# Chunk 1's values scaled in the attention, the router weights split behind the first norm, and normed tiles turned one by one

## The chip, the cores and the metric

The kernel runs on one core of a Trainium2 chip. The metric is the device time in microseconds of one execution; the median of three runs stands for the kernel. The core has TensorE (matrix products; its weight loads are listed apart as PEld), VectorE (DVE), ScalarE (ACT), GpSimd (POOL) and SyncE (SP), which here issues nearly all DMAs. Each engine works through its own instructions in order, and waits on semaphores that other engines and DMAs raise.

## The reference

One transformer block on x of 4 x 2048 x 256, in float32, with a layer norm behind each half:

```python
x = layernorm(x + attention(x))      # 16 heads of 16, each taken to 32 latent values, rotary, causal
x = layernorm(x + experts(x))        # router: relu(x @ rw1 + rb1) @ rw2 + rb2, the top 2 of 8 experts
```

The attention takes q, k and v of each head to 32 values, rotates q and k, takes q through one more 32 x 32 layer, and does a causal softmax over 2048 keys. The result is taken back to 16 values a head and through a 256 x 256 output layer. The router has a hidden layer of 1024. Each expert (256 to 1024 to 256, relu) takes at most 1024 tokens; the two results of a token are added with softmax weights.

## The kernel before

The program runs in five stages, each a block that all engines begin and end together: `project_heads`, `attend`, `mix_and_route`, `experts` and `normalize`. Tokens go in 16 chunks of 512 (four tiles of 128 rows each).

In `attend`, TensorE does three kinds of product in an order that a planner writes out beforehand: maximum units (scores whose only use is the row maximum, reduced by VectorE from four PSUM banks), scores (ScalarE takes their exponential) and weighings (probabilities by values). A unit on the diagonal is reduced at line 1095 by an instruction that adds a mask, keeps the maximum, and also writes the masked scores into `edge_sum`, which nothing reads; it has four buffers (`MAXB`). Ahead of it a bare semaphore instruction stands at line 1093. There are 640 such units. The raw result of 64 chunks (a group of four heads by 512 tokens) goes to HBM by `store_y`; it also holds the sums by which it must be divided.

Some of the next stage's data is brought in by the attention. On SP, `first_rows` loads the sums of chunks 0 and 1, the values of chunk 0 into `kept.yk`, the tokens of chunk 0 and the router weights. VectorE's `first_recips` takes the sums' reciprocals for both chunks, SP stores them (`first_recips`) and loads them back spread over 128 partitions for chunk 0 (`spread_recips`, into `kept.rk`), and when VectorE has reduced its last unit, `scale_first` multiplies `kept.yk` by `kept.rk` (line 1129).

In `mix_and_route`, each chunk goes through these steps:
- scaling (line 1534, VectorE): values by divisors, into `yt`; for chunk 0 the attention has done it;
- `mix` (line 1407, TensorE): the output layer, in two halves of two tiles each;
- `moments_of` (VectorE): z = mix plus x (line 1549, in two halves), its statistics and moments; with ScalarE's `deviation` the scale and shift of the norm;
- `norm` (line 1488, ScalarE): four normed tiles into `x1`;
- `turn_x1` (line 1394, TensorE): the tiles are transposed, two column halves `k` of four tiles each, behind one wait for all four tiles (`x1_done`);
- ScalarE's high part (line 1497) and VectorE's low part (line 1524) of the turned tiles: products in float32 are made of high and low parts;
- `router` (line 1419), eight blocks of six products, each followed by ScalarE's relu; the second layer (line 1428), ScalarE's copy of it (line 1507), the logits (line 1436), then VectorE's choice of experts, the positions, and GpSimd's scatter.

The steps of successive chunks interleave. At the head of the stage TensorE is asked for `mix` of chunk 0, `mix` of chunk 1, and then step 0 (turning chunk 0, router of chunk 0, and so on). VectorE's list at the head is: a memset, the low part of the router weights `rw1_low` (line 1645, which needs ScalarE's high part, line 1510), `moments_of` of chunk 0 with the scaling of chunk 1 between its two halves (line 1551), and the wait for the constants; ScalarE waits for the same constants ahead of step 0. SP's list at the head is: values, tokens and divisors of chunk 1 (`load(1)`, `load_divisors(1)`), the sums of the next chunks, seven constant loads (line 1313), the last sums, and then chunk 2's data, for which it waits for the mix and z of chunk 0.

Of the kernel before, what the change touches and what calls it, by code (L numbers as in the profile page):

```python
# [64 lines left out]
class Carried:  # L65
# [21 lines left out]
    def open_rows(self, nc, ctx):  # L87
        s = Scope(nc, ctx, "kept", side="right")
        self.yk = s.sb("yk", [P, KC, CH])
        self.rk = s.sb("rk", [P, KC, CH])  # L90
        self.xr = s.sb("xr", [P, TT, C])
        self.sums = s.sb("sums", [P, EARLY * H * CH // P])
        self.rw1 = s.sb("rw1", [P, KC, HID])
        self.y_raw = s.sb("y_raw", [P, 2, CH])
# [713 lines left out]
def attend(nc, a, d, kept, first):  # L808
# [10 lines left out]
    with ExitStack() as ctx:  # L819
# [4 lines left out]
        v_st = sb("v_st", [P, 2, NC, TT, HG * L])  # L824
        probs = sb("probs", [P, PROBS, HG, CH])
        edge = first.edge
        edge_sum = sb("edge_sum", [P, MAXB, CH])
        empty_rows = sb("empty_rows", [P, 8, ROW])
        empty_ids = sb("empty_ids", [P, 8])
        partial_max = sb("partial_max", [P, 2, HG * TT, NC])  # L830
# [42 lines left out]
        def _(sp):  # L873
# [31 lines left out]
            def first_rows():  # L905

                for i in range(2):
                    sp.wait_ge(y_out[i], 16 * G * NC // 2)
                load_sums(sp, d, slice(0, EARLY), kept.sums[:], kept.sums_in[0])
                load_values(sp, d, 0, kept.yk, kept.rows_in[0])  # L910
                sp.dma_start(kept.xr[:], x_src[0]).then_inc(kept.rows_in[0], 16)
                sp.dma_start(kept.rw1[:], a["rw1"].rearrange("(k p) n -> p k n", p=P)).then_inc(kept.rw1_in, 16)

# [39 lines left out]
                    load_next += 1  # L953
            for n in range(put_next, CHUNKS):
                put_shift(n)
            for n in range(store_next, CHUNKS):
                store_y(n)
            sp.wait_ge(disp_zeroed, 16 * EMPTY)
# [123 lines left out]
        def _(dve):  # L1082
            dve.wait_ge(kept.consts_in, 32)

            def reduce_unit(u):
                g, c, j, t, kb = MU[u]
                m = chunk_of(g, c)
                bank = max_ps[u % MAXB]
                dve.wait_ge(unit_scored, u + 1)
                if kb < c:  # L1090
                    nc.vector.tensor_reduce(partial_max[:, m % 2, j * TT + t, kb:kb + 1], bank[:], AX.X, ALU.max).then_inc(unit_reduced, 1)  # L1091
                else:
                    dve.sem_inc(kept.due, 1)
                    for head, tile, at, end in unit_parts(u):
                        last = nc.vector.tensor_tensor_reduce(  # L1095
                            out=edge_sum[:, u % MAXB, at:end], in0=bank[:, at:end], in1=edge[:, CH - end + at:CH], scale=1.0,
                            scalar=LEAST, op0=ALU.add, op1=ALU.max, accum_out=partial_max[:, m % 2, head * TT + tile, kb:kb + 1])
                    last.then_inc(unit_reduced, 1)

# [21 lines left out]
                dve.wait_ge(kept.sums_in[0], 16)  # L1121
                nc.vector.reciprocal(kept.sums[:], kept.sums[:]).then_inc(kept.recip_done, 1)

            def scale_first():

                dve.wait_ge(kept.rows_in[0], 48)
                dve.wait_ge(kept.recip_in[0], 16 * KC)
                for k in range(KC):
                    nc.vector.tensor_tensor(kept.yk[:, k], kept.yk[:, k], kept.rk[:, k], ALU.mult).then_inc(kept.y_scaled, 1)

            for u in range(NU + 4):
                if u < NU:
# [5 lines left out]
                    combine_max(UNITS_THROUGH.index(u + 1))  # L1138
                if u + 1 == UNITS_THROUGH[chunk_of(SLOTS - 1, 0)]:
                    first_recips()  # L1140
            scale_first()


EPS = 1e-5
# [4 lines left out]
def mix_and_route(nc, a, d, kept, early):  # L1149
# [8 lines left out]
    with ExitStack() as ctx:  # L1158
# [11 lines left out]
        ones_b = sb("ones_b", [P, P], BF16)  # L1170
        rev = sb("rev", [P, E])
        ident, w_out, b_out = kept.ident, kept.w_out, kept.b_out
        yk = [kept.yk[:], sb("yk", [P, KC, CH])[:]]
        rk = [kept.rk[:], sb("rk", [P, KC, CH])[:]]
        sums = [sb(f"sums{i}", [(batch.stop - batch.start) * H, CH]) for i, batch in enumerate(BATCHES)]
        xr = [kept.xr[:], sb("xr", [P, TT, C])[:]]
# [103 lines left out]
        def ready(engine, signal, value):  # L1280

            if value > 0:
                engine.wait_ge(signal, value)

        @block.sync
        def _(sp):
# [18 lines left out]
                buf = c[1] % ROUND  # L1305
                sp.dma_start(z_rows[chunk], x1[:, buf, :, 0:C]).then_inc(x1_out[buf], 16)

            load(1)
            load_divisors(1)
            stored_y(3 * G)  # L1310
            load_sums(sp, d, BATCHES[0], sums[0][:], sums_in[0])
            for dst, src in loads:
# [12 lines left out]
            def step(c):  # L1325
                chunk = {k: c[0] * ROUND + (c[1] + k) for k in (1, 3)}
                if not is_last(c, 3):

                    ready(sp, y_scaled, count(c, KC, 2 * KC))
                    ready(sp, biased, count(c, 1, 2))  # L1330
                    load(chunk[3])
                    if chunk[3] == BATCHES[1].start:
                        ready(sp, recips_out, 48)
                    load_divisors(chunk[3])
                if c[1] == 1:
                    store_batch(1)
                if not is_last(c, 1):
                    store(after(c, 1), chunk[1])
                if not is_first(c):

                    done = after(c, -1)
                    ready(sp, scattered[done[1] % ROUND], count(done, 16 * 2 * TT, 16 * 2 * TT, bufs=ROUND))
                    sp.sem_inc(rows_free, 1)
# [43 lines left out]
        @block.tensor  # L1387
        def _(pe):
            def turn_x1(c):
                ready(pe, x1_done, count(c, TT, TT))  # L1390
                for k in range(KC):
                    ready(pe, x1t_split, count(c, KC, k + 1 - KC))
                    for t in range(TT):
                        last = nc.tensor.transpose(xt_ps[k][:, t * P:(t + 1) * P],
                                                   x1[:, c[1] % ROUND, t, k * P:(k + 1) * P], ident[:])
                    last.then_inc(x1_turned, 1)

            def mix(c):

                ready(pe, y_scaled, count(c, KC, KC))  # L1400
                y = kept.yk if is_first(c) else yt
                for i in range(2):
                    if not is_first(c):
                        ready(pe, z_done, count(c, 2, i - 1))
                    for t in range(2):
                        for k in range(KC):
                            last = nc.tensor.matmul(mix_ps[i][:, t, :], y[:, k, (2 * i + t) * P:(2 * i + t + 1) * P],
                                                    w_out[:, k], start=(k == 0), stop=(k == KC - 1))
                    last.then_inc(mixed, 1)
# [109 lines left out]
        def _(dve):  # L1519
# [21 lines left out]
            def moments_of(c):  # L1541
                sub = c[1] % SUBS
                for i in range(2):
                    ready(dve, mixed, count(c, 2, i + 1))
                    ready(dve, biased, count(c, 1, 1))
                    if c[1] >= SUBS:
                        ready(dve, x1_done, count(c, TT, TT - TT * SUBS))
                    x = kept.xr if is_first(c) else xb[:, sub]
                    nc.vector.tensor_tensor(z[:, sub, 2 * i:2 * i + 2], mix_ps[i][:], x[:, 2 * i:2 * i + 2],
                                            ALU.add).then_inc(z_done, 1)  # L1550
                    if is_first(c) and i == 0:
                        scale_y((0, 1))
                for t in range(TT):
                    if t % 2 == 0:
                        ready(dve, z_done, count(c, 2, t // 2 + 1))
# [85 lines left out]
                    scale_y(after(c, 2))  # L1641

            nc.vector.memset(rw2[:, :, E:L], 0.0).then_inc(prepared, 1)
            ready(dve, rw1_split, 1)
            nc.vector.tensor_tensor(rw1_low[:], rw1[:], rw1_high[:].bitcast(F32), ALU.subtract).then_inc(prepared, 1)
            moments_of((0, 0))
            ready(dve, set_up, SET_UP)
            ready(dve, consts_in, 16 * len(loads))
            nc.vector.tensor_copy(before[:], before_f[:]).then_inc(prepared, 1)
# [491 lines left out]
```

## Time and profile before

| | |
|---|---|
| median of three runs (lowest to highest) | 2834.35 us (2833.57 to 2836.03) |
| the profiled execution's own time | 2832.26 us |
| its span, first to last instruction | 2830.2 us |
| mean granted TensorE clock | 0.975 |
| busy: TensorE, its weight loads | 2698.1 us (95%), 1866.2 us (66%) |
| busy: VectorE, ScalarE, GpSimd | 2090.3 us (74%), 1786.0 us (63%), 761.2 us (27%) |

The profile is of one execution, and its span is 2.06 us shorter than that execution's time. Times in it count from the first instruction. Matmuls are pipelined, so a busy TensorE is not TensorE at its peak. The mix stage begins at 2049.4 us. A granted clock of 1.00 is 2.4 GHz, 0.50 is 1.2 GHz.

### The profile page before, as it was taken

The numbers are of one execution on the slowest core, as the hardware profiler recorded it, in microseconds if no ns is written. First come the engines' busy times: TensorE is split into PE (matmuls) and PEld (weight loads), VectorE is DVE, ScalarE is ACT, GpSimd is POOL, SyncE is SP. The second block draws the span as 40 slices with busy tenths as digits, with TensorE's granted clock in tenths as the row PEclk, the third lists the DMA queues.
The fourth block names the chain that finished last, engine by engine and source line by source line (L and its number), as shares of the span: only waits on it lengthen the run. The fifth ranks groups of instructions, "written<-read, shape, count | busy, mean of one in ns | idle before, by whom it ended". The sixth has DMA issues, their size and how long they took to land. (4 is left out here: it accounts for less than half of the span.)

```text
span 2830.2 us, 46886 instructions
## 1 busy us (share of the span) xinstructions
PE 2698.1 (95%) x16154; PEld 1866.2 (66%) x16154; DVE 2090.3 (74%) x5500; ACT 1786.0 (63%) x3322; POOL 761.2 (27%) x721
## 2 busy tenths in 40 slices
PE   8999989999999999999999999999889996999991
PEld 7888845666655566666665566555467774999991
DVE  7888879888887888888888888887255553545444
ACT  5666626677777777776777766777644443655554
POOL 7888820100100110110010010011125553222222
PEclk9999979999999999999999999999999997999995
DMA  7878863243432432533433233341074432343317
GB/s 231 279 266 284 282 158 87 65 111 82 113 98 76 109 92 57 132 83 90 103 97 90 71 91 90 92 98 43 10 226 153 130 105 78 77 103 85 72 23 245
DMA packets 241853, 337.91 MB, mean 119 GB/s; under 512 B 37986, under 2 KB 125195, under 8 KB 240336
## 3 DMA queue, kind: packets, MB, share of 16 engines
q1 hardware_dynamic: 223952, 311.72, 38.6%
q0 software_dynamic: 17664, 23.19, 4.1%
q8 instruction: 129, 2.11, 0.3%
q14 instruction: 108, 0.88, 0.1%
HBM read 191.47 MB, written 152.86 MB: 122 GB/s over the span
## 5 line engine op out<-in xcount | busy, mean ns | idle before, releaser
L1044 ACT ACTIVATE att_probs<-att_score_bank 128x512 f32<-128x512 f32 (+1 forms) x2240 | 1126.7, 596 | 459.2 <-PE att_score_bank L987 449.3
L1091 DVE TENSOR_REDUCE att_partial_max<-att_max_bank 128x1 f32<-128x512 f32 x1536 | 979.8, 682 | 174.5 <-PE att_max_bank L973 172.8
L987 PE MATMUL att_score_bank<-att_q_st,att_k_st 98*128 98x512 f32 (+3 forms) x1792 | 578.6, 381 | 7.8 <-DMA att_q_st<-att_max_rows 6.0
L973 PE MATMUL att_max_bank<-att_k_st,att_q_st 96*128 96x512 f32 (+3 forms) x1792 | 569.1, 373 | 1.6 <-DVE att_partial_max L1091 0.8
L1073 POOL TENSOR_SCALAR_AFFINE_SELECT att_probs<-att_probs 128x512 f32<-128x512 f32 x256 | 162.6, 637 | 1496.2 <-ACT att_probs L1044 1496.1
L1004 PE MATMUL att_acc_bank<-att_probs,att_v_st 128*32 128x512 f32 (+3 forms) x5120 | 528.2, 536 | 0.0
L1095 DVE CUSTOM_DVE_ANT_0 att_edge_sum<-att_max_bank,first_edge 128x256 f32<-128x256 f32 (+3 forms) x1024 | 459.5, 483 | 65.5 <-PE att_max_bank L973 64.7
L987 PEld LDWEIGHTS att_score_bank<-att_q_st,att_k_st 98*128 98x128 f32 x1792 | 319.4, 189 | 165.6 <-ACT att_probs L1044 82.2
L973 PEld LDWEIGHTS att_max_bank<-att_k_st,att_q_st 96*128 96x128 f32 x1792 | 329.3, 190 | 134.4 <-DVE att_partial_max L1091 52.6
L1004 PEld LDWEIGHTS att_acc_bank<-att_probs,att_v_st 128*32 128x32 f32 x5120 | 136.2, 109 | 248.0 <-issue 141.0
L288 POOL TENSOR_TENSOR proj_op_low<-proj_turned,proj_op_high 128x512 fp32r<-128x512 f32 x192 | 244.8, 1299 | 45.6 <-ACT proj_op_high L448 43.3
L1860 ACT ACTIVATE exp_hid_high<-exp_hid_bank,exp_b 128x512 fp32r<-128x512 f32 x128 | 88.3, 690 | 157.7 <-PE exp_hid_bank L1802 147.7
L1769 POOL DMA_INDIRECT z_rows<-exp_eo,exp_row_ids x64 | 108.5, 1695 | 287.4 <-DVE exp_eo L1922 241.5
L973 PE MATMUL att_max_bank<-first_k,att_q_st 96*128 96x512 f32 (+3 forms) x432 | 169.1, 413 | 6.7 <-DMA att_v_st<-v_tokens 6.0
L1500 ACT ACTIVATE mix_hid<-mix_hid_bank,mix_rb 128x512 f32<-128x512 f32 x128 | 87.9, 686 | 135.5 <-PE mix_hid_bank L1419 135.5
L1366 POOL DMA_INDIRECT dispatched<-mix_x,mix_scatter_idx x128 | 129.2, 1010 | 146.6 <-DVE mix_x L1627 110.9
L448 ACT ACTIVATE proj_op_high<-proj_turned 128x512 fp32r<-128x512 f32 x192 | 121.3, 632 | 67.5 <-DVE proj_turned L517 65.8
L987 PE MATMUL att_score_bank<-att_q_st,first_k 98*128 98x512 f32 (+3 forms) x432 | 150.6, 398 | 0.0
L1933 DVE TENSOR_TENSOR exp_hid_low<-exp_hid,exp_hid_high 128x512 fp32r<-128x512 f32 x128 | 88.6, 692 | 83.8 <-ACT exp_hid L1863 83.8
L1819 PE MATMUL exp_eo_bank<-exp_w_high,exp_hid_high 128*128 128x256 f32 x512 | 146.1, 285 | 0.0
L1819 PE MATMUL exp_eo_bank<-exp_w_high,exp_hid_low 128*128 128x256 f32 x512 | 144.9, 283 | 0.0
L1819 PE MATMUL exp_eo_bank<-exp_w_low,exp_hid_high 128*128 128x256 f32 x512 | 144.9, 283 | 0.0
(239 smaller groups left out, 4228.2 us busy)
## 6 DMA issues: line engine op xcount, KB each, us to landing
qk_parts<-proj_parts SPq DMA_DIRECT2D x64, 1024.0 KB, 5.2
att_k_st<-qk_parts SPq DMA_DIRECT2D x168, 256.0 KB, 6.6
att_q_st<-qk_parts SPq DMA_DIRECT2D x159, 256.0 KB, 4.6
v_tokens<-proj_v_tok SPq DMA_DIRECT2D x64, 256.0 KB, 4.6
att_v_st<-v_tokens SPq DMA_DIRECT2D x64, 256.0 KB, 7.5
y_heads<-kept_y_raw SPq DMA_DIRECT2D x64, 256.0 KB, 2.3
exp_w<-in_ew SPq DMA_DIRECT2D x16, 1024.0 KB, 8.4
first_q<-qk_parts SPq DMA_DIRECT2D x33, 256.0 KB, 4.5
```

The costliest lines, as they stand in the source:

```text
L288: nc.gpsimd.tensor_tensor(op_low[:, c % OPS, i], turned[:, c % 2, i], op_high[:, c % OPS, i].bitcast(F32), ALU.subtract).then_inc(lows_don ...
L448: nc.scalar.activation(op_high[:, c % OPS, i], turned[:, c % 2, i], ACT.Copy).then_inc(highs_done, 1)
L973: last = nc.tensor.matmul(max_ps[u % MAXB][:, at:end], q_tile(n)[0:3 * L, head, tile * P:(tile + 1) * P], k_tile(g, kb)[0:3 * L, head, 0:e ...
L987: last = nc.tensor.matmul(score_ps[h % SCOREB][:, i * (CH - q0):(i + 1) * (CH - q0)], k_tile(g, kt // TT)[:, j + i, (kt % TT) * P:(kt % TT ...
L1004: last = nc.tensor.matmul(acc[j * L:(j + 1) * L, q0:CH], v_st[:, g % 2, kt // TT, kt % TT, j * L:(j + 1) * L], probs[:, k % PROBS, j, q0:C ...
L1044: nc.scalar.activation(probs[:, k % PROBS, j:j + heads, q0:CH], score_ps[h % SCOREB][:, 0:heads * (CH - q0)].rearrange("p (j n) -> p j n", ...
L1073: nc.gpsimd.affine_select(out=block_probs, in_=block_probs, pattern=[[0, HG], [1, P]], compare_op=ALU.is_ge, fill=zero, base=0, channel_mu ...
L1091: nc.vector.tensor_reduce(partial_max[:, m % 2, j * TT + t, kb:kb + 1], bank[:], AX.X, ALU.max).then_inc(unit_reduced, 1)
L1095: last = nc.vector.tensor_tensor_reduce(out=edge_sum[:, u % MAXB, at:end], in0=bank[:, at:end], in1=edge[:, CH - end + at:CH], scale=1.0, ...
L1366: pool.indirect_dma_start(d["disp"], bass.IndirectOffsetOnAxis(ap=scatter_idx[:, c[1] % SUBS, kt:kt + 1], axis=0), x1[:, c[1] % ROUND, kt ...
L1769: pool.indirect_dma_start(d["z"], bass.IndirectOffsetOnAxis(ap=row_ids[:, q % RING, t:t + 1], axis=0), eo[:, q % 2, t, :], None, compute_o ...
L1819: last = nc.tensor.matmul(eo_ps[i][:, t, :], x[:, m, part], w[:, sub, m], start=(m == 0 and n == 0), stop=(m == MC - 1 and n == 2))
```

## The change

Chunk 1's values get a kept buffer of their own (`yk1`); the attention loads them with those of chunk 0, loads chunk 1's divisors into `kept.rk` once chunk 0 has been scaled, and scales chunk 1 behind chunk 0. In the mix stage SP loads only the tokens of chunk 1 at the head; `mix` of chunk 1 reads `yk1`, and the loading of chunk 3, which goes into the same buffer, waits for it. The scaling between the halves of chunk 0's z is gone. VectorE does `moments_of` of chunk 0 ahead of `rw1_low`. `turn_x1` waits for each normed tile by itself. `edge_sum` has two buffers, and its instruction waits for the unit before the previous one.

```diff
@@ open_rows
         self.yk = s.sb("yk", [P, KC, CH])
+        self.yk1 = s.sb("yk1", [P, KC, CH])
@@ attend
-        edge_sum = sb("edge_sum", [P, MAXB, CH])
+        edge_sum = sb("edge_sum", [P, 2, CH])
@@ attend, first_rows (SP)
                 load_values(sp, d, 0, kept.yk, kept.rows_in[0])
+                load_values(sp, d, 1, kept.yk1, kept.rows_in[1])
@@ attend, SP, behind the loop over the score groups
             for n in range(put_next, CHUNKS):
                 put_shift(n)
+            sp.wait_ge(kept.y_scaled, KC)
+            load_recips(sp, d, 1, kept.rk, kept.recip_in[1])
             for n in range(store_next, CHUNKS):
                 store_y(n)
@@ attend, reduce_unit (VectorE)
                 else:
+                    if u >= 2:
+                        dve.wait_ge(unit_reduced, u - 1)
                     dve.sem_inc(kept.due, 1)
                     for head, tile, at, end in unit_parts(u):
                         last = nc.vector.tensor_tensor_reduce(
-                            out=edge_sum[:, u % MAXB, at:end], in0=bank[:, at:end], in1=edge[:, CH - end + at:CH], scale=1.0,
+                            out=edge_sum[:, u % 2, at:end], in0=bank[:, at:end], in1=edge[:, CH - end + at:CH], scale=1.0,
@@ attend, VectorE, at its end
-            scale_first()
+            scale_first(0, kept.yk, 48)
+            scale_first(1, kept.yk1, 32)
@@ mix_and_route
-        yk = [kept.yk[:], sb("yk", [P, KC, CH])[:]]
+        yk = [kept.yk[:], kept.yk1[:]]
@@ mix_and_route, SP at the head
-            load(1)
-            load_divisors(1)
+            sp.dma_start(xr[1], x_src[1]).then_inc(chunk_in[1], 16)
             stored_y(3 * G)
@@ mix_and_route, SP, step
+                    if is_first(c):
+                        ready(sp, mixed, 4)
                     ready(sp, y_scaled, count(c, KC, 2 * KC))
@@ turn_x1 (TensorE)
-                ready(pe, x1_done, count(c, TT, TT))
                 for k in range(KC):
                     ready(pe, x1t_split, count(c, KC, k + 1 - KC))
                     for t in range(TT):
+                        if k == 0:
+                            ready(pe, x1_done, count(c, TT, t + 1))
@@ mix (TensorE)
-                y = kept.yk if is_first(c) else yt
+                y = (kept.yk, kept.yk1)[c[1]] if c[1] < EARLY else yt
@@ moments_of (VectorE)
-                    if is_first(c) and i == 0:
-                        scale_y((0, 1))
@@ mix_and_route, VectorE at the head
             nc.vector.memset(rw2[:, :, E:L], 0.0).then_inc(prepared, 1)
+            moments_of((0, 0))
             ready(dve, rw1_split, 1)
             nc.vector.tensor_tensor(rw1_low[:], rw1[:], rw1_high[:].bitcast(F32), ALU.subtract).then_inc(prepared, 1)
-            moments_of((0, 0))
```

## Rows read from the trace of the kernel before

**Rows 1.** Busy by stretch: us, PE, PEld, DVE, ACT, POOL, clock, DMA, GB/s.
```profile
520.00:1000.00 480.00, 480.00 (x3017) 288.59 (x3015) 411.21 (x1139) 339.52 (x675) 48.31 (x76) 1.00 0.40 98
...
2049.00:2085.00 36.00, 25.52 (x121) 19.81 (x122) 16.66 (x35) 16.16 (x26) 5.15 (x6) 0.86 0.61 186
2085.00:2335.00 250.00, 249.61 (x1451) 190.61 (x1452) 138.46 (x565) 120.00 (x208) 132.63 (x114) 1.00 0.48 148
```

**Rows 2.** Timeline, mix stage's head: start, length, engine, line, operation [idle before].
```profile
2049.38 1.31 SPq L117 DMA_DIRECT2D mix_yk<-y_heads  x2
...
2049.42 3.69 PE L1407 MATMUL mix_mix_bank<-kept_w_out,kept_yk 128*128 128x256 f32 x16 [1.52 <-PEq L819]
...
2051.23 1.21 SPq L138 DMA_DIRECT2D mix_rk<-y_recips  x2
...
2051.35 2.29 DVE L1645 TENSOR_TENSOR mix_rw_low<-kept_rw,mix_rw_high 128x2048 fp32r<-128x2048 f32 x1 [1.63 <-ACT mix_rw_high L1510]
...
2053.95 3.03 SPq L1313 DMA_DIRECT2D mix_rb<-in_rb  x1
...
2059.24 0.43 SPq L1313 DMA_DIRECT2D mix_row_ids<-in_row_ids  x1
...
2060.10 1.29 DVE L1534 TENSOR_TENSOR mix_yt<-mix_yk,mix_rk 128x512 f32<-128x512 f32 x2 [5.86 <-DMA mix_rk<-y_recips]
2061.32 0.68 DVE L1549 TENSOR_TENSOR mix_z<-mix_mix_bank,kept_xr 128x512 f32<-128x512 f32 x1
...
2061.45 4.95 PE L1407 MATMUL mix_mix_bank<-kept_w_out,mix_yt 128*128 128x256 f32 x11 [8.33 <-DVE mix_yt L1534]
...
2064.41 2.08 ACT L1488 ACTIVATE mix_x<-mix_z,mix_shift,mix_rstd 128x256 f32<-128x256 f32 x4 [0.44 <-DVE mix_shift L1564]
```

**Rows 3.** Timeline, from the turning of chunk 0 to its router.
```profile
2067.10 1.01 PEld L1394 LDWEIGHTS mix_xt_bank<-kept_ident,mix_x 128*128 128x128 f32 x8
...
2068.01 1.08 ACT L1497 ACTIVATE mix_x1t_high<-mix_xt_bank 128x512 fp32r<-128x512 f32 x2 [1.53 <-PE mix_xt_bank L1394]
2068.64 1.29 DVE L1524 TENSOR_TENSOR mix_x1t_low<-mix_xt_bank,mix_x1t_high 128x512 fp32r<-128x512 f32 x2 [4.12 <-ACT mix_x1t_high L1497]
...
2070.08 0.47 PE L1419 MATMUL mix_hid_bank<-mix_x1t_high,mix_rw_high 128*128 128x512 f32 x1 [1.72 <-DVE mix_x1t_low L1524]
```

**Rows 4.** DMA issues of 2049 to 2075: KB each, us to landing.
```profile
mix_row_ids<-in_row_ids SPq DMA_DIRECT2D x1, 32.0 KB, 2.8
```

**Rows 5.** Busy by stretch (as rows 1), around gaps of TensorE.
```profile
2364.00:2365.80 1.80, 1.06 (x8) 0.97 (x8) 0.00 (x0) 0.60 (x1) 1.20 (x2) 1.00 0.02 2
2365.80:2368.90 3.10, 0.00 (x0) 0.00 (x0) 2.63 (x14) 0.00 (x0) 2.48 (x3) 0.62 0.06 14
...
2061.45:2066.10 4.65, 4.65 (x11) 3.75 (x12) 2.67 (x12) 1.99 (x5) 0.00 (x0) 0.50 0.35 109
2068.40:2070.08 1.68, 0.00 (x1) 0.03 (x1) 1.44 (x3) 0.70 (x2) 0.07 (x1) 1.00 0.79 276
```

**Rows 6.** Timeline, turning in a later chunk.
```profile
2194.91 1.08 ACT L1488 ACTIVATE mix_x<-mix_z,mix_shift,mix_rstd 128x256 f32<-128x256 f32 x2
...
2196.07 0.85 PEld L1394 LDWEIGHTS mix_xt_bank<-kept_ident,mix_x 128*128 128x128 f32 x8 [0.84 <-ACT mix_x L1488]
...
2196.21 0.60 ACT L1507 ACTIVATE mix_l<-mix_l_bank 128x512 f32<-128x512 f32 x1 [0.22 <-PE mix_l_bank L1428]
...
2196.89 0.97 PEld L1436 LDWEIGHTS mix_small_bank<-mix_fold,mix_l 128*128 128x128 f32 x8
```

**Rows 7.** Line 1283 (waits of the mix stage): count, ns min/median/max, first and last start.
```profile
L1283 PEldq EVENT_SEMAPHORE  x78: 51/51/51, 2054.3 to 2362.9; - x78
```

**Rows 8.** SP's waits from 1800 to 2110: us, times, longest.
```profile
SPq L896 <- ACT kept_y_raw L1036: 86.1, 5, 42.8
```

**Rows 9.** Line 1093, columns as rows 7.
```profile
L1093 DVEq EVENT_SEMAPHORE  x640: 21/21/811, 365.2 to 1997.5; - x160
```

**Rows 10.** Waits in the attention, 500 to 2049: us, times, longest.
```profile
DVE att_edge_sum L1095 <- PE att_max_bank L973: 58.6, 51, 2.9
...
PEld att_max_bank L973 <- DVE att_partial_max L1095: 31.6, 67, 0.8
```

More of the change, by code:

```diff
@@ L1122, in first_recips, with scale_first @@
                 nc.vector.reciprocal(kept.sums[:], kept.sums[:]).then_inc(kept.recip_done, 1)
-            def scale_first():
-                dve.wait_ge(kept.rows_in[0], 48)
-                dve.wait_ge(kept.recip_in[0], 16 * KC)
+            def scale_first(chunk, yk, values):
+                dve.wait_ge(kept.rows_in[chunk], values)
+                dve.wait_ge(kept.recip_in[chunk], 16 * KC)
                 for k in range(KC):
-                    nc.vector.tensor_tensor(kept.yk[:, k], kept.yk[:, k], kept.rk[:, k], ALU.mult).then_inc(kept.y_scaled, 1)
+                    nc.vector.tensor_tensor(yk[:, k], yk[:, k], kept.rk[:, k], ALU.mult).then_inc(kept.y_scaled, 1)
             for u in range(NU + 4):
```

## The prediction

> **What bounds the kernel now.** I read the busy table by stretch first. In the attention (a slice of it is shown) and in chunks 1 to 13 of the mix stage TensorE's busy time fills the stretch; the first 36 us of the mix stage are the exception, with 25.52 us of 36.00 [rows 1]. So time can be won there, or by shortening TensorE's own work, which no part of the change does. The timeline of those 36 us comes second; the reader should follow one chain in it. The mix products of chunk 0 end at 2049.42 + 3.69 = 2053.11. VectorE first does the router weights' low part (2.29 us, itself behind ScalarE's high part), then half of chunk 0's z, and then, in its queue, stands before the scaling of chunk 1: it waits 5.86 us for chunk 1's divisors and works 1.29 us. Only at 2061.32 does the second half of chunk 0's z start, although its products have been ready for 8.2 us. From there the norm's first tile is 3.09 us away (2064.41). TensorE has waited 8.33 us for the same scaling [rows 2]. It then turns chunk 0's normed tiles from 2067.10, ScalarE takes the high part at 2068.01, VectorE's low part ends at 2069.93, and the router starts at 2070.08 [rows 3]. From that start to 2335 TensorE is busy 249.61 of 250 us after 2085 [rows 1], so a router that starts earlier moves everything behind it by as much, if nothing else holds.
>
> **The head of the mix stage, new order.** Chunk 1's values and divisors are loaded and multiplied in the attention; the low part of the router weights comes behind chunk 0's norm. Step by step on the clock of before:
> - Second half of z: products ready at 2053.11, plus 0.15 for the signal (the low part's end, 2069.93, to the router's start, 2070.08 [rows 3]): 2053.26. Its first half is done by then, since nothing stands ahead of it.
> - First normed tile begins 3.09 later, 2056.35; four tiles take 2.08: 2058.43 [rows 2].
> - Chunk 1's mix now follows chunk 0's at once: again 3.69, to 2056.80, just ahead of the first normed tile's end.
> - Turning: from the first weight load to ScalarE's high part 0.91 us for four tiles, at 0.13 a tile (1.01 for eight) [rows 3]. Tile by tile, three of four are turned while the norm still runs: 0.91 - 3 x 0.13 = 0.52 after the last tile, and 0.1 for the signal: 2059.05.
> - From the high part to the router 2070.08 - 2068.01 = 2.07 [rows 3]: 2061.12.
>
> That is 8.96 us earlier. The low part of the router weights (2.29) now lies from some 2056.4 to 2058.7, under ScalarE's norm and the turning; VectorE's next work, the split, starts 0.63 us after the high part (2068.64 against 2068.01), at 2059.7, so 1 us of cover is left. If that cover were gone, each us would delay the split, and the router behind it.
>
> **What is late next: the constants.** ScalarE and VectorE both wait for seven constant loads before the first turned tile is read; behind that wait stand the whole first step on both engines, and TensorE's router. The last of them is issued at 2059.24 [rows 2] and lands 2.8 us later [rows 4], at 2062.0. Ahead of it SP loses the four loads of values and divisors, 1.31 + 1.21 and two short gaps, some 2.6 us [rows 2]: 2059.4, or 0.3 later than the turned tile. The one issue that took 3.03 us [rows 2] stood behind a full queue, and four loads fewer may shorten it: then the cost is 0. If the loads came no earlier at all it would be 2062.0 - 2059.05 = 2.9. I take 0.3, as the shift of SP's own issues is what the rows give.
>
> **The clock.** Before, the array stood idle from 2053.11, and the first 4.65 us of chunk 1's mix ran at a granted 0.50, that is 1.2 GHz; at that rate they did the work of 2.3 us [rows 5]. Now the array has, between its last mix product (2056.80) and the router (2061.12), 4.3 us with only eight turned tiles. The rows either side: 1.68 us idle kept 1.00; a stretch with eight tiny products and 3.10 us idle after them came down to a mean of 0.62 [rows 5]. The new gap is nearer the second. If it falls, the router's first stretch runs at 1.2 GHz; it costs 2.3 at most (the 4.65 us above), 0 if the clock stays. I take the fall and 1.5. The Trainium skill ("TensorE: Matmul & The Clock Gate", Part 1) says that an idle array is put back to half rate and only sustained work releases it; by that rule alone the gap is paid, by the row of 1.68 us it is not, and the sum would be 7.0 or 8.5. This case's trace shows both sides of it, 0.50 and 1.00.
>
> **Turning tile by tile in the other 15 chunks.** There TensorE starts turning at 2196.07, as soon as the last normed tile is there (2194.91 + 1.08). ScalarE's copy of the second layer, which TensorE does just before, starts at 2196.21, so an earlier start could win some 0.14 at most (an estimate from those two). But the logits behind it start at 2196.89, which is when ScalarE has finished that copy (2196.21 + 0.60 and a signal) [rows 6]. So the gain is eaten by that copy: 0. Three more waits a chunk cost 51 ns each on the queue [rows 7]; all but the last are met early, under the second layer. Bounds: 15 x 0.14 = 2.1 won, 45 x 0.051 = 2.3 lost; 0 is taken for the copy's sake.
>
> **In the attention.** Two more loads of values on SP (1.31 for a pair [rows 2]) where the first chunk's go, two of divisors (1.21) once that chunk is scaled, and a wait of SP for the scaling. Behind that wait is only the store of the last chunk, for which SP already waits up to 42.8 us [rows 8]. VectorE's two products (1.29) lie in the time that it has nothing left to reduce. Cover gone, they would cost 1.29 + 1.21 and a landing. Nothing: 0.
>
> The scratch of the masked maxima shrinks to two buffers and gets a wait: 640 masked units, each with one more semaphore instruction, of 21 ns by the one that each has already [rows 9], 13.4 us in all. They are handled ahead of an engine that is 411.21 of 480.00 us busy [rows 1]; the wait is for the unit before the previous one, long done. It shows only where VectorE stood waiting for the product: 51 times [rows 10], so 1.1 us of VectorE, of which TensorE feels a part: I take 0.2, bounds 0 and 13.4. The Trainium skill ("VectorE: DVE Perf Modes", The DRAIN you can't avoid) has chained instructions take the same time with a semaphore each as with one at the end; by that the term is 0, by the row's duration if nothing hid it, 13.4. No row here shows the doubled wait.
>
> SP's new wait for chunk 1's mix ahead of loading chunk 3 is met at 2056.8, some 20 us before SP comes there; behind it are that load and the stores of normed rows. 0.
>
> **Sum.** 8.96 - 0.3 - 1.5 - 0.2 = 7.0 us less. The profiled execution took 2832.26 (span 2830.2 and 2.06 around it), so 2825.3 for it; the median of the runs is 2834.35, 2.1 above, and 2834.35 - 7.0 = 2827.3.
>
> **Rivals.**
> - The clock stays at 2.4 GHz in the gap: 1.5 more, 2825.8. For it: the eight tiles lie inside the gap, leaving 2 us fully idle. Against: the row with a mean of 0.62.
> - The constants become the bound and come as late as now: 2.6 less of the gain, 2829.9. For it: an issue of 3.03 us among them; against: the queue ahead of it gets shorter.
> - The extra wait slows the attention. It decides from 7.0 / 640 = 11 ns a unit; at the full 21 ns the kernel takes 13.4 more in the attention, 2834.35 - 7.2 + 13.4 = 2840.6, slower. For it: TensorE's weight loads waited 67 times, 31.6 us, for just these maxima [rows 10]. Against: VectorE itself waited for products, and the instruction lies under one of half a us.
> - The head is shortened, but the gain is given back in the first steps, because chunk 2's divisors (a chain of reciprocal, store, load) hold its mix: 0 to 3 us left, 2833. For it: VectorE stood waiting for them before too; against: that chain starts with the first split and so moves with it.
>
> **Chances.** Forecast 0.45, clock stays 0.25, constants 0.10, attention 0.12 (half of it past 0.2%), given back 0.08. A measurement of this kernel tells about 0.2%, 5.7 us, from no change. Faster: nearly all of the forecast (0.41), the second (0.25), half of the third (0.05): 0.71. Slower: 0.07 with something for what I don't see. The rest, 0.22, within. The range: from a kept clock with no constants' cost and part of the turning gain (2834.35 - 9.0 - 1.8, 2823.5) to the constants and clock together with some of the wait (7.0 - 2.6 - 2, 2832.0); outside are the attention's rival and part of the last.
>
> **What would show it.** The second half of z near 2053.3 after a mix stage that begins at the same place; no wait of VectorE for divisors at the head; TensorE's idle time before the router some 2 us; the granted clock from 2060 to 2064; SP's last constant landing. In the attention, TensorE's span (start of the mix stage, 2049.4) should not move by more than 0.5. The forecast is wrong if the stage begins later, or if the router starts after 2063.

## The result, and the profile after

The changed kernel takes 2828.36 us (median of 12 runs, 2824.26 to 2834.66), the kernel before 2835.95 on the same chip (12 runs, 2833.57 to 2841.36): a ratio of 0.9973 [0.9966, 0.9981], or 7.6 us less (9.6 to 5.4 by the interval). The forecast was 7.0 less.

The page of the changed kernel, its span and TensorE's share; the profiled execution took 2830.7 us:

```profile
span 2828.7 us, 46886 instructions
...
PE 2703.0 (96%) x16154; PEld 1869.5 (66%) x16154; DVE 2092.8 (74%) x5500; ACT 1785.7 (63%) x3322; POOL 760.1 (27%) x721
```

The span is only 1.5 us shorter than before, though the medians differ by 7.6. So the span is no place to read the change. Here the mix stage starts at 2053.85 instead of 2049.42; of these 4.4 us, 2.3 had arisen when the attention started, in a stage that nobody touched, and 2.1 arise in the attention. What the head does is therefore read as time into the mix stage, from its first product ("into the stage" below). The timeline of the head, changed kernel (columns as rows 2):

```profile
2053.81 0.39 SPq L1315 DMA_DIRECT2D mix_xr<-in_x  x1
...
2053.85 7.15 PE L1416 MATMUL mix_mix_bank<-kept_w_out,kept_yk 128*128 128x256 f32 x32 [1.51 <-PEq L820]
2053.92 0.22 DVE L1650 MEMSET mix_rw<- 128x192 f32 x1 [36.85 <-PEq L820]
...
2055.86 0.69 DVE L1558 TENSOR_TENSOR mix_z<-mix_mix_bank,kept_xr 128x512 f32<-128x512 f32 x1 [1.72 <-PE mix_mix_bank L1416]
...
2057.58 0.69 DVE L1558 TENSOR_TENSOR mix_z<-mix_mix_bank,kept_xr 128x512 f32<-128x512 f32 x1 [1.03 <-PE mix_mix_bank L1416]
...
2058.21 1.65 SPq L1319 DMA_DIRECT2D mix_row_ids<-in_row_ids  x1
...
2060.57 2.28 DVE L1653 TENSOR_TENSOR mix_rw_low<-kept_rw,mix_rw_high 128x2048 fp32r<-128x2048 f32 x1
2060.69 2.08 ACT L1497 ACTIVATE mix_x<-mix_z,mix_shift,mix_rstd 128x256 f32<-128x256 f32 x4 [0.44 <-DVE mix_shift L1571]
...
2063.24 1.08 ACT L1506 ACTIVATE mix_x1t_high<-mix_xt_bank 128x512 fp32r<-128x512 f32 x2 [0.48 <-PE mix_xt_bank L1403]
2063.87 1.29 DVE L1533 TENSOR_TENSOR mix_x1t_low<-mix_xt_bank,mix_x1t_high 128x512 fp32r<-128x512 f32 x2 [0.88 <-ACT mix_x1t_high L1506]
...
2065.31 0.77 PE L1428 MATMUL mix_hid_bank<-mix_x1t_high,mix_rw_high 128*128 128x512 f32 x1 [1.72 <-DVE mix_x1t_low L1533]
```

Both mixes are one run of 32 products. The second half of z starts 3.73 us into the stage (11.90 before [rows 2]) and waits for its products alone; the first normed tile comes at 6.84 (14.99), the high part of the turned tiles at 9.39 (18.59 [rows 3]), the router at 11.46 (20.66): 9.2 us earlier. VectorE has nothing to do for 36.85 us ahead of the stage; the moved scaling ends where this idle time begins.

Busy time by stretch, changed kernel (columns as rows 1), the first 36 us of the stage and, inside them, the router's first stretch and the next:

```profile
2053.85:2089.85 36.00, 33.45 (x151) 26.07 (x152) 21.83 (x49) 17.30 (x28) 5.09 (x6) 0.91 0.81 245
...
2065.31:2071.20 5.89, 5.89 (x14) 4.63 (x15) 5.89 (x11) 1.09 (x2) 4.65 (x2) 0.50 0.68 222
2071.20:2074.00 2.80, 2.80 (x13) 2.27 (x13) 0.00 (x0) 1.10 (x3) 0.02 (x1) 0.97 0.35 109
```

TensorE fills 33.45 of 36 us (25.52 [rows 1]). But part of that is slow work: the router's first 14 products run at a granted 0.50, that is 1.2 GHz, 0.43 us apart, and the next ones 0.23 us: 14 x 0.20 = 2.8 us lost. ScalarE's copy of the second layer of chunk 0 comes at 27.41 us (33.82 before), so 6.4 of the 9.2 us are left there.

The last of the seven constants, in the list of DMA issues (KB, us to landing), then VectorE's wait in the attention's tail and the line of its timeline behind that wait, changed kernel:

```profile
mix_row_ids<-in_row_ids SPq DMA_DIRECT2D x1, 32.0 KB, 3.1
```

```profile
DVE kept_yk L1135 <- DMA kept_rk<-y_recips: 10.4, 1, 10.4
```

```profile
2015.55 1.52 DVE L1135 TENSOR_TENSOR kept_yk<-kept_yk,kept_rk 128x512 f32<-128x512 f32 x2 [10.42 <-DMA kept_rk<-y_recips]
```

The constant lands at 2058.21 + 3.1 = 2061.3, 1.9 us ahead of the high part that needs it. The wait for chunk 1's divisors, 5.86 us at the head before [rows 2], is 10.4 us in the attention's tail, where it holds up nothing: the scaling ends at 2015.55 + 1.52 = 2017.07, and the 36.85 us follow.

The masked units' semaphore instruction, changed kernel (columns as rows 7; the row of before is in rows 9):

```profile
L1099 DVEq EVENT_SEMAPHORE  x640: 21/196/906, 367.5 to 2001.3; - x160
```

There are still 640 of them, so the new wait shares an instruction with the old increment; but its median is 196 ns instead of 21. One case, first VectorE's reduction of a unit, then the semaphore instruction of the unit after the next (columns as above, start rounded to 0.1):

```profile
860.41 0.68 DVE L1095 TENSOR_REDUCE att_partial_max<-att_max_bank 128x1 f32<-128x512 f32 x1
```

```profile
L1099 DVEq EVENT_SEMAPHORE  x1: 164/164/164, 861.0 to 861.0; - x1
```

The instruction waits for this reduction, which ends at 861.09. It starts ahead of that, at 860.97, and ends 0.05 us behind it. Matched in this way over the whole trace, 353 of the 638 instructions with the wait begin before the unit that they wait for has ended, and each of them ends 45 to 48 ns after it; the other 285 take 50 ns. So VectorE's queue does read ahead of VectorE's finished work, and the median stands between two kinds of case. From the first instruction to the last it is 1633.8 us, 1.5 more than before; 0.2 was forecast for TensorE.

### The profile page after: what moved, and what is told of

Read it like the earlier page. It is cut to its first block and busy times, and to the rows that moved or that the text cites. A ratio compares the mean times of both kernels' runs of the same rounds, so it can differ in the third digit from the quotient of the medians.

```text
span 2828.7 us, 46886 instructions
## 1 busy us (share of the span) xinstructions
PE 2703.0 (96%) x16154; PEld 1869.5 (66%) x16154; DVE 2092.8 (74%) x5500; ACT 1785.7 (63%) x3322; POOL 760.1 (27%) x721
```

## The experiments

My theory after the result: the moved scaling gives nearly all, the two small edits at the head about 1.3 us, the fallen clock and the masked units' wait take some of it back. Rivals: the order of the split does it, the wait costs nothing (and the attention's 1.5 us are scatter), or the clock costs nothing that is not lost elsewhere anyway. Times "into the stage" are as above; the kernel before has its router at 20.66 and the copy of chunk 0's second layer at 33.82. Runs of one group share the runs of the kernel before. The ratios are those on record; they need not equal the quotient of two medians.

**The low part of the router weights first again** (the rest of the change kept):

```diff
-            moments_of((0, 0))
             ready(dve, rw1_split, 1)
             nc.vector.tensor_tensor(rw1_low[:], rw1[:], rw1_high[:].bitcast(F32), ALU.subtract).then_inc(prepared, 1)
+            moments_of((0, 0))
```

> The changed kernel with VectorE's low part of the router weights put back ahead of chunk 0's moments. Theory (the scaling was the stall, the order of the split is worth little): the low part can start only 1.95 us into the mix stage and takes 2.29, so the first half of z starts near 4.1 us into the stage instead of 2.0 and the second near 4.75 instead of 3.76; the router starts about 1.0 us later than in the changed kernel (12.4 us into the stage instead of 11.45). Rival (the order of the split is the main part of the gain): the router starts 3 us or more later.

VectorE's timeline:

```profile
2053.83 2.29 DVE L1652 TENSOR_TENSOR mix_rw_low<-kept_rw,mix_rw_high 128x2048 fp32r<-128x2048 f32 x1 [1.63 <-ACT mix_rw_high L1519]
2056.04 1.28 DVE L1558 TENSOR_TENSOR mix_z<-mix_mix_bank,kept_xr 128x512 f32<-128x512 f32 x2
```

Both halves of z stand behind the low part; the router comes at 12.44, so the order is worth 0.98 us there. A single run: 2827.66 us, which says little. The clock did not fall in this execution, and the copy of the second layer came at 25.6, ahead of the changed kernel's 27.41.

**All four tiles waited for at once** (the rest kept):

```diff
+                ready(pe, x1_done, count(c, TT, TT))
                 for k in range(KC):
...
-                        if k == 0:
-                            ready(pe, x1_done, count(c, TT, t + 1))
```

> The changed kernel with one wait for all four normed tiles ahead of turning, as before. Theory: in chunk 0 three tiles of 0.13 us no longer lie under the norm, so the router starts 0.3 to 0.4 us later (11.8 us into the stage); in the later chunks nothing, since the logits wait for the copy of the second layer, so the steps from chunk 2 on are as long as with the change (18.7 to 19.0 us). Rival (the tile-wise wait helps in each chunk): each later step is 0.1 us longer, 1.5 us over the stage.

The router comes at 11.78, 0.32 later; the steps from one chunk's second layer to the next are the same (18.69 to 19.03 us), in both kernels. So turning tile by tile is worth 0.32 us at the head and nothing in the 15 other chunks. A single run: 2830.26 us.

**The two small edits without the moved scaling** (kernel before, with the norm's moments first and the wait tile by tile):

```diff
-                ready(pe, x1_done, count(c, TT, TT))
...
+                        if k == 0:
+                            ready(pe, x1_done, count(c, TT, t + 1))
...
+            moments_of((0, 0))
             ready(dve, rw1_split, 1)
...
-            moments_of((0, 0))
```

> The kernel before with the two other edits alone: moments of chunk 0 ahead of the low part of the router weights, and tiles turned one by one. Chunk 1's values are loaded and scaled in the mix stage as before. Theory (the wait for chunk 1's divisors is what bounded the head): the second half of z still starts only after that scaling, near 11.9 us into the stage, and the router near 20.2 to 20.7 us; time as before, within 1 us. Rival (the two small edits carry a good part): the router starts 2 us or more earlier than the 20.66 us of before.

VectorE's timeline:

```profile
2054.61 0.69 DVE L1550 TENSOR_TENSOR mix_z<-mix_mix_bank,kept_xr 128x512 f32<-128x512 f32 x1 [1.71 <-PE mix_mix_bank L1408]
2064.57 1.29 DVE L1535 TENSOR_TENSOR mix_yt<-mix_yk,mix_rk 128x512 f32<-128x512 f32 x2 [9.27 <-DMA mix_rk<-y_recips]
2065.78 0.68 DVE L1550 TENSOR_TENSOR mix_z<-mix_mix_bank,kept_xr 128x512 f32<-128x512 f32 x1
```

VectorE reaches the wait for chunk 1's divisors sooner and waits 9.27 us instead of 5.86; the second half of z comes no earlier (13.17 us into the stage, 11.90 before), and the router at 21.42, 0.7 later than the expectation's range. 2836.61 us (11 runs) against 2836.67 (16), 0.9998 [0.9989, 1.0007]: alone they give nothing.

**The clock held by fillers** (the change, and filler products by the output weights into a bank that is written anew before it is read; four of 128 columns stand ahead of the turned tiles' waits, three of 256 behind the turning):

```diff
+            def filler(times, n=P):
+                for i in range(times):
+                    nc.tensor.matmul(l2_ps[:, 0:n], w_out[:, 0, 0:P], w_out[:, 1, 0:n], start=True, stop=True)
...
                         if k == 0:
+                            if is_first(c):
+                                filler(1)
                             ready(pe, x1_done, count(c, TT, t + 1))
...
+                    filler(3, C)
```

> The changed kernel with filler products on TensorE while it waits for chunk 0's normed tiles and for the router (four of 128 columns between the tiles, three of 256 columns behind the turning; they go into a bank that is written afresh before it is read). Theory (the clock falls in the gap and the router's first products run at 1.2 GHz): granted clock 1.00 throughout the head, the router's first products 0.23 us apart instead of 0.43, the copy of chunk 0's second layer 2.8 us earlier in the stage than in the profiled execution of the changed kernel, and 1.5 to 2.8 us off the median. Rival (the products are slow because of the DMAs that run beside them): 0.43 us apart as before, no gain, and the fillers cost up to 0.3 us.

Busy by stretch of this kernel, the gap and the router's first stretch; below it TensorE's waits of 2066 to 2140 us (us in total, times, longest), and SP's timeline where its next issues stand:

```profile
2061.80:2066.12 4.32, 3.77 (x23) 2.71 (x22) 3.43 (x5) 2.86 (x6) 0.07 (x1) 1.00 0.58 155
2066.12:2072.00 5.88, 5.88 (x26) 4.84 (x27) 5.88 (x11) 2.17 (x4) 4.74 (x2) 1.00 0.70 238
```

```profile
PE mix_mix_bank L1423 <- DVE mix_yt L1551: 1.6, 1, 1.6
```

```profile
2078.42 4.73 SPq L1693 DMA_DIRECT2D exp_b<-in_eb  x2
2083.27 1.21 SPq L118 DMA_DIRECT2D kept_yk<-y_heads  x2
```

The clock stays at 1.00, the router starts at the same 11.47, its products are 0.23 us apart, and the copy of the second layer comes at 24.63: 2.78 us earlier. But the step from chunk 1's second layer to chunk 2's takes 20.45 us instead of 18.69. In it TensorE waits for chunk 3's scaling: chunk 3's values are issued only when SP has issued the experts' first weights. At the end of the mix stage 1.08 us of the 2.78 are left. The median, 2830.13 us (6 runs), 0.9971 [0.9959, 0.9983], shows no gain over the changed kernel; 1.5 to 2.8 had been expected.

**The wait alone** (kernel before, four scratch buffers kept):

```diff
                 else:
+                    if u >= 2:
+                        dve.wait_ge(unit_reduced, u - 1)
                     dve.sem_inc(kept.due, 1)
```

> The kernel before with one edit: the 640 masked maximum units wait for the unit before the previous one, as in the change; the scratch keeps its four buffers and nothing else changes. Theory (this wait is what lengthens the attention by 1.3 to 1.5 us in the four kernels that have it): the copies of the raw results run late against the kernel before by an amount that grows evenly, 0.02 us a chunk, some 1.35 us between chunk 4 and chunk 62, and the semaphore instruction of line 1093 has a median near 200 ns instead of 21. Rival (the smaller scratch or the later place of the attention does it): no growth, as in the kernel with the two small edits (0.05 us).

**The wait away** (the change, with four scratch buffers again, in the space of the router weights, which are loaded when the last unit is reduced):

```diff
-        edge_sum = sb("edge_sum", [P, 2, CH])
+        edge_sum = kept.rw1[:].rearrange("p k (u n) -> p (k u) n", n=CH)
...
-                    if u >= 2:
-                        dve.wait_ge(unit_reduced, u - 1)
...
-                            out=edge_sum[:, u % 2, at:end], in0=bank[:, at:end], in1=edge[:, CH - end + at:CH], scale=1.0,
+                            out=edge_sum[:, u % MAXB, at:end], in0=bank[:, at:end], in1=edge[:, CH - end + at:CH], scale=1.0,
```

> The changed kernel without that wait: the masked scores are written to four buffers that lie in the router weights' own buffer, and the router weights are loaded only when VectorE has reduced its last unit (some 48 us before they are read). Theory: no growth between chunks 4 and 62 (below 0.2 us), the head of the mix stage as in the changed kernel (router 11.46 us into it), 1.3 us off its median. Rival (the attention is longer for another reason): the growth stays.

The semaphore instruction with the wait alone:

```profile
L1095 DVEq EVENT_SEMAPHORE  x640: 21/200/905, 365.3 to 1999.0; - x160
```

and in the changed kernel without it:

```profile
L1098 DVEq EVENT_SEMAPHORE  x640: 21/21/810, 366.7 to 1999.1; - x160
```

From the first to the last: 1633.7 and 1632.4 us; before 1632.3 [rows 9]. A single execution can jump by 1 to 2 us somewhere, so I took all traces: by how much ScalarE's copies of the raw result, counted from the attention's first unit, fall behind those of the kernel before between chunk 4 and chunk 62. Eight executions with the wait: 1.29, 1.30, 1.45, 1.39, 1.69, 0.76, 2.63 and 1.51 us, mean 1.5; the 2.63 contains one jump of 1.2, the 0.76 one of -0.4. Four without it: 0.05, -0.10, 0.28 and -0.52, mean -0.1. Chunk 62 is not the end: counted on from chunk 4 to the mix stage's first product, the eight give 0.5 to 3.0 us (mean 2.1) and the four -0.2 to 0.2 (mean 0.1). So the wait costs some 1.5 us up to chunk 62 and some 2.1 in all. Alone, as the only edit, it gives 1.69 and 2.8, so neither the smaller scratch nor the added loads are needed for it. The medians don't show it: 2835.74 us (10 runs) alone, 0.9999 [0.9990, 1.0009], and 2828.19 (10) without, 0.9976 [0.9967, 0.9986], where 1.3 less than the changed kernel had been expected; both intervals are over 5 us wide.

**The clock held, and the loads of the next chunks ahead of the experts' weights**:

```diff
-            early.load_first(sp)
...
                 load_divisors(chunk[3])
+                if is_first(c):
+                    early.load_first(sp)
```

> The kernel with the filler products, and on SP the loads of chunk 3 ahead of the experts' first weights instead of behind them. Theory (with the head at its shortest, chunk 3's divisors come too late, which gave back 1.75 us in the third step of the stage): that step takes 18.7 us instead of 20.45, TensorE no longer waits 1.6 us for chunk 3's scaling, and the whole 2.8 us of the clock are kept to the end of the stage. Rival (another wait, of the same length, stands behind it): the step stays above 20 us or the loss moves to the next one.

TensorE's waits of 2061 to 2135 us:

```profile
PE mix_hid_bank L1436 <- DVE mix_x1t_low L1542: 0.4, 1, 0.4
```

The wait for chunk 3 is gone, the step takes 18.69 us again, and the experts' first turned tile comes at 331.79 into the stage (334.72 in the changed kernel): the 2.8 us of the clock are now kept. In both traces of the next kernel, which has the same order of loads, the step is 18.69 too. 2827.46 us (7 runs), 0.9972 [0.9961, 0.9983].

**All together** (clock held, loads first, wait away, and the statistics of chunk 0's first two tiles between the two halves of z; only the last part's call is shown):

```diff
+                    if is_first(c):
+                        stats_of(c, 2 * i, 2 * i + 2)
```

> All that the runs point to: the changed kernel with filler products, chunk 3's loads ahead of the experts' weights, no wait of the masked units (scratch in the router weights' buffer), and chunk 0's statistics of the first two tiles taken between the two halves of z. Theory: the norm starts 0.6 us earlier (6.2 us into the stage), the router at 10.9, the attention does not grow; against the changed kernel 0.6 for the statistics, 1.35 for the attention and some 1.5 to 2.8 for the clock, so 3 to 5 us below its median and 11 to 12.5 below the kernel before. Rival (the head is bound by the constants from here on): the router stays at 11.4 and the sum is 0.6 smaller.

The timeline of its second profiled execution, from z to the router:

```profile
2050.15 7.14 PE L1423 MATMUL mix_mix_bank<-kept_w_out,kept_yk 128*128 128x256 f32 x32 [1.52 <-PEq L820]
...
2052.15 0.69 DVE L1573 TENSOR_TENSOR mix_z<-mix_mix_bank,kept_xr 128x512 f32<-128x512 f32 x1 [1.71 <-PE mix_mix_bank L1423]
...
2052.88 0.75 DVE L1563 BATCH_NORM_STATS2 mix_stats<-mix_z 128x6 f32<-128x256 f32 x2
...
2053.88 0.69 DVE L1573 TENSOR_TENSOR mix_z<-mix_mix_bank,kept_xr 128x512 f32<-128x512 f32 x1 [0.25 <-PE mix_mix_bank L1423]
...
2061.09 0.47 PE L1435 MATMUL mix_hid_bank<-mix_x1t_high,mix_rw_high 128*128 128x512 f32 x1 [0.43 <-DVE mix_x1t_low L1541]
```

Two of the four statistics fill VectorE's idle time between the halves, and the router comes at 10.94, 0.52 earlier than in the changed kernel. 2824.93 us (5 runs), 0.9961 [0.9948, 0.9975]. In a third group it ran beside the changed kernel:

> The kernel with all that the runs point to, beside the changed one on the same chip. Theory: 3 to 5 us below the changed kernel's median, and a narrower spread, since the clock in the head is no longer left to chance. Rival (the gains of its parts are lost in the spread of the earlier stages): within 1.5 us of it.

> The changed kernel itself once more, as the measure for the next one on the same chip. Both theories: 0.996 to 0.998 of the kernel before, and in its profile the same head (router 11.46 us into the stage), with the clock falling in the gap or, in some executions, not.

All together: 2823.67 us (5 runs, 2822.62 to 2828.15) against 2836.39 before, 0.9961 [0.9947, 0.9975]. The changed kernel: 2828.94 (9 runs, 2826.89 to 2832.18), 0.9976 [0.9966, 0.9986]. The medians are 5.3 us apart and four of the five runs lie below all nine, so this version is the faster one, though the two intervals overlap. The low clock of the changed kernel in this execution (columns as rows 1):

```profile
2065.56:2068.97 3.41, 2.95 (x7) 2.40 (x8) 3.41 (x2) 0.02 (x1) 2.53 (x2) 0.50 0.97 293
```

The clock came back after 3.4 us instead of 6.8 (2064.54 to 2071.37 in the first execution), and the copy of the second layer came at 25.98 instead of 27.41.

**The moved scaling alone** (the change without the new order and without the wait tile by tile):

```diff
-            moments_of((0, 0))
             ready(dve, rw1_split, 1)
...
+            moments_of((0, 0))
...
+                ready(pe, x1_done, count(c, TT, TT))
```

> The changed kernel with the two small edits of the head undone at once: the low part of the router weights ahead of chunk 0's moments, and one wait for the four normed tiles. Theory (the parts add: 0.98 us for the order of the split, 0.32 for the tile-wise turning, the rest for the moved scaling): the router starts 12.75 us into the stage, 7.9 us before the 20.66 of the kernel before; time 5 to 8 us below the kernel before. Rival (without the small edits the constants or the split hold the head): the router starts after 13.5.

The router comes at 12.78, 7.88 earlier than before. Busy by stretch from there:

```profile
2067.05:2073.00 5.95, 5.95 (x26) 4.91 (x27) 5.89 (x11) 2.24 (x4) 4.70 (x2) 1.00 0.33 118
```

The clock stayed at 1.00, and the copy of the second layer comes at 25.94, as early as in the changed kernel's better execution. Then the step from chunk 1's second layer to chunk 2's takes 21.74 us instead of 18.69: TensorE waits for chunk 3's scaling here too, and behind that wait its clock is at 0.50 for 3.4 us. TensorE's wait in this trace and, below it, in that of the kernel before with the masked units' wait alone:

```profile
PE mix_mix_bank L1415 <- DVE mix_yt L1542: 1.2, 1, 1.2
```

```profile
PE mix_mix_bank L1409 <- DVE mix_yt L1536: 2.1, 1, 2.1
```

That second kernel has the old head, and its step takes 21.01 us (19.19 in the kernel before, with a wait of 0.33). With the loads in their old order the wait stands in four of ten traces; it needs neither the held clock nor the shorter head. The median: 2829.36 us (10 runs), 0.9974 [0.9965, 0.9983].

## Why the prediction was right, point by point

- **The head** went as worked out, because VectorE's queue held chunk 0's ready products behind chunk 1's scaling. Forecast into the stage, from the clock of before: second half of z 3.84, first normed tile 6.93, high part 9.63, router 11.70; measured 3.73, 6.84, 9.39, 11.46. By parts, the moved scaling gives 7.88 us of the 9.2, the order of the split 0.98, turning tile by tile 0.32; the sum is 9.18. The two small parts need the large one.
- **The constants** were taken as 0.3 us late. They landed 1.9 us early: the issue that took 3.03 us [rows 2] took 0.58 with four loads fewer ahead of it, the second case that the prediction named. That a full queue was the reason is not shown.
- **The clock** fell, as forecast against the rival that it stays, but the term was mis-sized: 2.8 us instead of 1.5 in the profiled execution, above the bound of 2.3; 2.6 in the kernel without the masked units' wait, whose head is the same, and about 1.4 in the changed kernel's second execution (25.98 against 24.63 with the clock held). The Trainium skill's statement that an idle array is put back to half rate ("TensorE: Matmul & The Clock Gate", Part 1) agrees with the 0.50 here; that the two traces with the low part first kept 1.00 over a longer gap it does not tell. That a kept clock gives those 2.8 us at the copy of the second layer is shown by the fillers.
- So the two small parts, worth 1.3 us at the router, are not seen in the time: 2828.94 against 2829.36 with the scaling alone. In both traces with the low part first the clock stayed through the gap, in all four with the new order and no fillers it fell, and up to the copy of the second layer that takes back as much. But the trace with the scaling alone lost 3.0 us in a later step, so it is argued, not shown, that this is why the medians are alike. Why the clock stayed in those two, whose gap is 1.0 and 1.3 us longer, is open.
- **The step that failed** is the wait in the attention: "the wait is for the unit before the previous one, long done" was wrong. In 353 of 638 units it is not done when VectorE's queue reads the wait; in the rest the instruction takes 50 ns instead of 21. No instruction was added, so the price of 21 ns for one more had no object. The 640 instructions take 175 us of the queue's time instead of 14; of these 161 us TensorE feels 1.5 to 2.1 us, or 2.3 to 3.3 ns a unit, far from the 11 at which the rival would have decided, but above the 0.2 that I took. The rule of the Trainium skill that I weighed there ("VectorE: DVE Perf Modes", The DRAIN you can't avoid) gave 0; it speaks of signals behind instructions, and the measurement of this wait differs from it.
- **Turning in the other chunks**: 0, as forecast.
- **The gain given back in the first steps** does not happen in the changed kernel (18.69 us a step). The mechanism is real one step on: with the clock held, 1.7 us are lost again, 1.6 of them in a wait for chunk 3's scaling, not chunk 2's. SP's order allows it, as the loads put first take the wait away. But the shorter head is not its cause: the same wait stands at 2.1 us in a trace with the old head, and it is absent in most traces with the new one.
- **The total.** The experts' first turned tile comes 341.03, 341.96 and 343.42 us into the stage in the three traces with the old head (mean 342.1), and 334.72, 334.80, 333.57 and 334.48 in the four with the new one and no fillers (334.4): 7.7 less; 2.3 of the 343.42 are the lost time of the step with chunk 3, and without that trace it is 7.1. With 1.5 to 2.1 more in the attention, where the wait is kept, that makes 5.0 to 6.2, at the lower end of the medians' interval, 5.4 to 9.6; the rest of the 7.6 is not found in the traces. The two errors, constants and head too dear by 0.5, clock and wait too cheap by 1.2 to 3.2, partly cancelled, so that 7.6 came out so near to 7.0 is in part luck. For the two profiled executions alone the times add up: 6.3 less in the mix stage, 2.1 more in the attention, 2.3 ahead of it and 0.4 behind, 1.5 less in all.
- **The signs of being wrong.** Two that the prediction named did appear: the mix stage begins 4.4 us later, and the router starts at 2065.31, after 2063. As clock times they were badly chosen, for 2.3 of the 4.4 us had arisen ahead of the attention and say nothing of the change; counted from the stage, the router is early (11.46 against 11.70). But the 2.1 us that arise in the attention are more than the 0.5 allowed there, and that sign was right: it points at the step that failed.

## What to carry to other kernels

Where products are ready and their consumer comes late, look at what stands ahead of it in its engine's queue: here a wait for other data, 5.86 us long, cost 7.9 us. After such a gain look at the next cover in turn (constants, clock, loads behind another stage's prefetch), since each can take part of it. Don't price a wait as free because its event lies two instructions back on the same engine; put it into the kernel alone, and read effects of 1 or 2 us from times within a stage, over several traces, as spans of one kernel scatter by more.

## What the runs showed of the hardware

- A wait of VectorE's queue for VectorE's own last but one unit raised the semaphore instruction's median from 21 to 196 and 200 ns: 50 ns where that unit had ended, 45 to 48 ns past its end where it had not (353 of 638, changed kernel). Two waits and the increment stayed one instruction (640 in every kernel).
- Executions of one and the same kernel, with an identical head, had the clock at 1.2 GHz for 3.4 and 6.8 us from the end of the same gap on; four products of 128 columns and three of 256 in that gap held 2.4 GHz.
- The unchanged projection ended up to 2.3 us apart in different executions (the attention's first masked unit at 365.2 and 367.5).
